# LoRA-A products of a down projection: four sequences per matmul in place of two, and the W0 sums moved between them

## The chip, the cores and the metric

The kernel runs on one core of a Trainium2 chip. The metric is the device time of one execution in microseconds (us); lower is better. The engines are called TensorE (PE in the rows, PEld for its loading of stationary operands), VectorE (DVE), ScalarE (ACT), GpSimd (POOL) and SyncE (SP; SPq is its queue of transfers).

## The reference

Eight sequences of 128 tokens with 512 features pass through two layers. The change is in the first, in a gated feed-forward part whose three projections each have an adapter (LoRA) of rank 16 that is picked per sequence; then come a linear layer W0 with eight adapters that are summed, and in the second layer a linear layer with a per-sequence mask, a routed set of 64 experts of rank 16, and two residual sums.

```python
def lora_add(base, inp, A, B):
    Ab = A[layer_idx][lora_indices]
    Bb = B[layer_idx][lora_indices]
    t = jnp.einsum('bri,bni->bnr', Ab, inp)
    return base + jnp.einsum('bor,bnr->bno', Bb, t) * SCALE
gate = lora_add(jnp.einsum('bnh,fh->bnf', x, W_gate), x, A_gate, B_gate)
up = lora_add(jnp.einsum('bnh,fh->bnf', x, W_up), x, A_up, B_up)
act = jax.nn.silu(gate) * up
down = lora_add(jnp.einsum('bnf,hf->bnh', act, W_down), act, A_down, B_down)
```

The W0 layer is `x @ W0.T + bias + sum over n of (x @ A_n.T) @ (c_n B_n).T`. The kernel adds the eight adapters' products to W0 itself ("W0 sums") and then multiplies once.

## The kernel before

Everything is kept with features on the 128 partitions and the 8 x 128 = 1024 tokens in the columns; a "half" is 512 tokens (four sequences), a "pair" 256 tokens (two). To keep the precision of float32, each operand is split into a rounded high part and a low part (the rest), and `mm3` makes a product of three matmuls: high x high (L1150), high x low (L1151), low x high (L1152). ScalarE writes high parts and VectorE low parts. The order of each engine's work is written out by hand; engines meet through semaphores only.

In order: gate and up projections over 11 tiles of 128 of the 1376 inner features (the last has 96 rows), each tile's halves going through Silu and a product into `act`; then the stage of the change; then the down projection (`wd_hl`, 10 tiles, 240 matmuls of 512 columns) and its last tile, whose 96 feature rows share their 128 partitions with 32 rows of masked LoRA products; then W0, and the second layer.

The stage of the change makes the products of `A_down` with `act`. For each pair of sequences (`p`) and each inner tile (`f`) a stack of 128 columns, `ad_st`, is the stationary operand: three copies of the 32 high columns (two sequences of rank 16) and one block of 32 low columns. GpSimd makes them from `ad_raw` in `split_ad` between its loads for the gate and up tiles. Two matmuls of 256 columns (L1302) send the high and the low part of `act` through it, and all 11 tiles add up in one PSUM bank per pair, banks 4 to 7. Partitions 0 to 31 then hold the high product, 96 to 127 the product of the low columns. For two pairs at a time ScalarE copies the former to `td_raw` (`td_copy`), VectorE adds the latter (`td_add`), masks out each sequence's foreign rows (`td_mask`), and both split the result into the last rows of `act` (`td_high`, `td_low`).

Between the pairs, TensorE makes the four blocks of the W0 sum (`la_hl`, `lb_hl`, 3 matmuls of 512 columns each, banks 0 and 1 in turn): blocks 0 and 1 behind pair 0, block 2 behind pair 1, block 3 behind pair 2. VectorE adds each to `w0_raw` (`w0_add`), ScalarE and VectorE split it (`w0_high`, `w0_low`).

The waits that matter: block k of W0 waits from k = 2 on until the block before last has been added (`w0_sum`, its bank is then free); the down projection's first tile waits for all four W0 sums before its first half (banks 0 to 3) and for both `td_add` before its second half (banks 4 to 7), 12 matmuls later. SyncE loads tile f of the down weights (from 2 on) when tile f - 2 has been split, and starts the loads of the masks (1 MB each) when the last A product is done (`td_ready`).

Of the kernel before, what the change touches and what calls it, by code (L numbers as in the profile page):

```python
# [28 lines left out]
F32 = mybir.dt.float32  # L29
F32R = mybir.dt.float32r  # L30
I32 = mybir.dt.int32
ALU = mybir.AluOpType
# [3 lines left out]
P = 128  # L36
BATCH, SEQ, D = 8, 128, 512
T = BATCH * SEQ
KD = D // P
HALF = T // 2  # L40
PAIR = 2 * SEQ
NPAIR = BATCH // 2
F = 1376
FT = -(-F // P)
FPAD = FT * P
F_LAST = F - (FT - 1) * P
RANK = 16
# [7 lines left out]
PREP = 5  # L55
ADD_AFTER = (2, 3, 5, 6, 9)
WC_RAW = 4
W0_AFTER = ((0, 1), (2,), (3,), ())
LAST_AFTER = (3, 5, 7)
NEG = -3.0e38  # L60
WARM_UP = 7
# [13 lines left out]
def build(nc, x_t, small_in, mask_w, w_gu, w_dn, a_gu, a_dn, b_three, b_gu, b_dn,  # L75
          lora_a, lora_b, w0_t, w1_t, bias1, wr_t, a_moe, b_moe, consts, out):
    with ExitStack() as ctx:
# [5 lines left out]
        def at(name, shape, dtype, offset):  # L83
            return nc.alloc_sbuf_tensor_at(name, shape, dtype, offset=base + offset)
# [7 lines left out]
        R_AD = R_S + 4 * KB  # L92
# [43 lines left out]
        b_other = at("b_other", [P, NPAIR, 2, P], F32R, R_ACT + 24 * KB)  # L136
        w_last_raw = at("w_last_raw", [P, KD, 2, P], F32, R_ACT + 28 * KB)

        ad_st = at("ad_st", [P, FT * NPAIR, 4, 32], F32R, R_AD)
        ad_raw = at("ad_raw", [P, BATCH, FT, RANK], F32, R_AD + 22 * KB)  # L140
        wd_raw = at("wd_raw", [P, 2, D], F32, R_T + 4 * KB)
        wd_hl = at("wd_hl", [P, 2, 2, D], F32R, R_X + 16 * KB)
# [99 lines left out]
        def ranks(b):  # L242

            return slice(RANK * (b % 2), RANK * (b % 2) + RANK)
# [16 lines left out]
        def evicted(f, s):  # L261

            return FIRST_EVICTED.index((f, s)) if (f, s) in FIRST_EVICTED else 2 * f + 2 + s
# [5 lines left out]
        def _(sp):  # L269
# [64 lines left out]

            load_wd(2)
            load_wd(3)
            sp.wait_ge(td_ready, NPAIR)
            load_mask(0)
            sp.dma_start(w1_raw[:], w1_t).then_inc(dma_cond_w, 16)
            load_mask(1)  # L340
# [49 lines left out]
        @block.gpsimd  # L390
        def _(pool):
            def load_a(g):
                for b in (4 * g + 2, 4 * g + 3):
                    adapter = pool.value_load(itok_all[0:1, b:b + 1], min_val=0, max_val=ADAPTERS - 1)
                    pool.dma_start(a_raw[:, b].rearrange("q k m r -> q (k m r)"),
                                   a_gu[bass.ds(adapter, 1)]).then_inc(dma_a_pool[g], 16)

            pool.wait_ge(dma_small, 16)
            load_a(0)
            nc.gpsimd.tensor_scalar(itok_first[:], itok_own, RANK, None, ALU.mult).then_inc(row_step, 1)  # L400
            pool.wait_ge(row_step, 1)
            nc.gpsimd.tensor_tensor(row_of[:], row_sb, itok_first[:].unsqueeze(1).broadcast_to([P, FT, NPAIR]),
                                    ALU.add).then_inc(row_step, 1)
            pool.wait_ge(row_step, 2)

            def load_b_first(g):

                for p in (2 * g, 2 * g + 1):
                    nc.gpsimd.indirect_dma_start(
                        b_first[0:F_LAST, p].rearrange("q u m f -> q (u m f)"), None, b_three,  # L410
                        bass.IndirectOffsetOnAxis(ap=row_of[0:F_LAST, 0, p:p + 1], axis=0)).then_inc(dma_b_first[g], 16)

            def load_b(f):

                for p in range(NPAIR):
                    nc.gpsimd.indirect_dma_start(  # L416
                        b_raw[f % 2][0:F_LAST, p].rearrange("q m f -> q (m f)"), None, b_gu,
                        bass.IndirectOffsetOnAxis(ap=row_of[0:F_LAST, f - 2, p:p + 1], axis=0)).then_inc(dma_b[f % 2], 16)

            def load_ad():  # L420
                for b in range(BATCH):
                    adapter = pool.value_load(itok_all[0:1, b:b + 1], min_val=0, max_val=ADAPTERS - 1)
                    pool.dma_start(ad_raw[:, b].rearrange("q f r -> q (f r)"),
                                   a_dn[bass.ds(adapter, 1)]).then_inc(dma_ad, 16)

            def split_ad(b):

                own = ad_st[:].rearrange("q (f p) c r -> q f p c r", p=NPAIR)[:, :, b // 2]
                nc.gpsimd.tensor_copy(own[:, :, 0:3, ranks(b)],
                                      ad_raw[:, b].unsqueeze(2).broadcast_to([P, FT, 3, RANK])).then_inc(ad_hi, 1)  # L430
                pool.wait_ge(ad_hi, b + 1)
                nc.gpsimd.tensor_tensor(own[:, :, 3, ranks(b)], ad_raw[:, b],
                                        own[:, :, 0, ranks(b)].bitcast(F32), ALU.subtract).then_inc(ad_lo, 1)

            load_b_first(0)
            load_a(1)
            pool.wait_ge(dma_x1[KD - 1], 16)
            load_b_first(1)
            for f in range(2, LAST):
                if f < 4:  # L440
                    pool.wait_ge(bf_lo, 3 * f - 3)
                else:
                    pool.wait_ge(b_hi, f - 3)
                    pool.wait_ge(b_lo, f - 3)
                load_b(f)
                if f == AD_LOADS_AFTER:
                    pool.wait_ge(up_ready, evicted(LAST, 1) + 1)
                    load_ad()
                if f == AD_SPLITS_AFTER[0]:
                    pool.wait_ge(dma_ad, 16 * BATCH)  # L450
                if f in AD_SPLITS_AFTER:
                    for b in range(2):
                        split_ad(2 * AD_SPLITS_AFTER.index(f) + b)
            pool.wait_ge(up_ready, 2 * FT)
            for p in range(NPAIR):
                nc.gpsimd.indirect_dma_start(
                    last_raw[F_LAST:P, p], None, b_dn,
                    bass.IndirectOffsetOnAxis(ap=row_of[0:P - F_LAST, 0, p:p + 1], axis=0)).then_inc(dma_bd, 16)
            def am_low(j):
                pool.wait_ge(am_hi, j + 1)  # L460
                nc.gpsimd.tensor_tensor(am_hl[:, j % AM_SLOTS, 1], am_raw[:, j % 2], am_hl[:, j % AM_SLOTS, 0].bitcast(F32),  # L461
                                        ALU.subtract).then_inc(am_lo, 1)

            def bm_low(o):
                pool.wait_ge(bm_hi, o + 1)
                nc.gpsimd.tensor_tensor(bm_hl[:, o % 2, 1], bm_raw[:, o % 2], bm_hl[:, o % 2, 0].bitcast(F32),
                                        ALU.subtract).then_inc(bm_lo, 1)

            for j in range(JT):
                am_low(j)  # L470
            for o in range(KD):
                bm_low(o)
# [3 lines left out]
        def _(act_e):  # L476
            def copy(out, in_):
                return nc.scalar.activation(out, in_, ACT.Copy)  # L478
# [200 lines left out]
                copy(w0_hl[:, 0, k], w0_raw[:, k]).then_inc(w0_hi, 1)  # L679

            def td_copy(g):
                act_e.wait_ge(td_ready, 2 * g + 2)
                copy(td_raw[F_LAST:P, 2 * g:2 * g + 2], ps[0:P - F_LAST, 4 + 2 * g:6 + 2 * g, 0:PAIR]).then_inc(td_copied, 1)

            def td_high(g):
                act_e.wait_ge(td_masked, g + 1)
# [88 lines left out]
        def _(dve):  # L775
# [154 lines left out]

            def td_add(g):
                dve.wait_ge(td_copied, g + 1)
                two = td_raw[F_LAST:P, 2 * g:2 * g + 2]
                nc.vector.tensor_tensor(two, two, ps[F_LAST:P, 4 + 2 * g:6 + 2 * g, 0:PAIR],
                                        ALU.add).then_inc(td_summed, 1)

            def td_mask(g):
                dve.wait_ge(td_summed, g + 1)
# [209 lines left out]
        def _(pe):  # L1148
# [138 lines left out]
            def act_part(f, h, lo, n):  # L1287
                at0 = f * 2 * T + h * T + lo
                return act[:, at0:at0 + n]
# [2 lines left out]
            pe.wait_ge(ad_lo, BATCH)  # L1292
            pe.wait_ge(glu_done, 2 * FT - 2)
            by_eviction = sorted(range(FT), key=lambda f: evicted(f, 1))
            for p in range(NPAIR):
                for f in by_eviction:
                    pe.wait_ge(act_hi, evicted(f, p // 2) + 1)
                    pe.wait_ge(act_lo, evicted(f, p // 2) + 1)
                    rows = slice(0, F_LAST if f == LAST else P)
                    stack = ad_st[rows, NPAIR * f + p].rearrange("p c r -> p (c r)")  # L1300
                    for h in range(2):
                        last = nc.tensor.matmul(ps[:, 4 + p, 0:PAIR], stack,  # L1302
                                                act_part(f, h, p * PAIR, PAIR)[rows],
                                                start=(f == by_eviction[0] and h == 0),
                                                stop=(f == by_eviction[-1] and h == 1))
                last.then_inc(td_ready, 1)
                if p == 0:
                    pe.wait_ge(lora_hi, 2)
                    pe.wait_ge(lora_lo, 2)
                    pe.wait_ge(glu_done, 2 * FT - 1)  # L1310
                for k in W0_AFTER[p]:
                    if k >= 2:
                        pe.wait_ge(w0_sum, k - 1)
                    cols = slice(k * P, k * P + P)
                    mm3(ps[:, k % 2], la_hl[:, 0, cols], la_hl[:, 1, cols], lb_hl[:, 0], lb_hl[:, 1], True,
                        True).then_inc(w0_ready, 1)


            pe.wait_ge(glu_done, 2 * FT)
# [235 lines left out]
```

## Time and profile before

| what | us |
|---|---|
| median of 3 runs | 356.58 (356.25 to 356.89) |
| profiled execution | 356.68 |
| its span, first to last instruction | 355.0 |
| TensorE busy | 351.1 (99%) |
| VectorE, ScalarE, GpSimd busy | 200.2, 143.6, 79.5 |

The profiled execution is 0.10 us above the median, and 1.7 us of it lie outside the span. In the rows below, times are from the span's start. A row that merges several instructions shows the shape of one of them (96 rows for 22 A products of which 20 have 128). Matmuls overlap: a duration goes from a matmul's start to its last result, and the next one starts long before that.

### The profile page before, as it was taken

The numbers are of one execution on the slowest core, as the hardware profiler recorded it, in microseconds if no ns is written. First come the engines' busy times: TensorE is split into PE (matmuls) and PEld (weight loads), VectorE is DVE, ScalarE is ACT, GpSimd is POOL, SyncE is SP. The second block draws the span as 40 slices with busy tenths as digits, with TensorE's granted clock in tenths as the row PEclk, the third lists the DMA queues.
The fourth block names the chain that finished last, engine by engine and source line by source line (L and its number), as shares of the span: only waits on it lengthen the run. The fifth ranks groups of instructions, "written<-read, shape, count | busy, mean of one in ns | idle before, by whom it ended". The sixth has DMA issues, their size and how long they took to land.

```text
span 355.0 us, 4760 instructions
## 1 busy us (share of the span) xinstructions
PE 351.1 (99%) x1744; PEld 298.3 (84%) x1744; DVE 200.2 (56%) x299; ACT 143.6 (40%) x194; POOL 79.5 (22%) x86
## 2 busy tenths in 40 slices
PE   8999999999999999999999999999999999999996
PEld 8899888888888888988888898888888888888886
DVE  4787665525542543576583575689888868501101
ACT  5676554423442432454463561566362443201100
POOL 2460647885420003000000000000041154002200
PEclk9999999999999999999999999999999999999999
DMA  6962334132210043398219009110052012101011
GB/s 216 320 169 87 114 130 136 50 115 92 78 37 0 0 173 119 97 361 316 62 30 277 35 6 398 70 39 22 2 177 61 0 59 80 41 30 61 30 59 59
DMA packets 14802, 37.31 MB, mean 105 GB/s; under 512 B 2272, under 2 KB 4224, under 8 KB 13504
## 3 DMA queue, kind: packets, MB, share of 16 engines
q1 hardware_dynamic: 11920, 31.21, 25.5%
q0 software_dynamic: 2432, 5.57, 5.4%
q10 hardware_dynamic: 432, 0.30, 0.3%
q8 instruction: 11, 0.18, 0.2%
q14 instruction: 7, 0.06, 0.0%
HBM read 34.97 MB, written 2.10 MB: 104 GB/s over the span
## 4 chain that ended last, share of the span: by engine, by line
PE 99%; DVE 0%; issue 0%
PE ps L1150 29%; PE ps L1151 29%; PE ps L1152 29%; PE ps L1172 3%; PE ps L1302 3%; PE ps L1393 1%; PE ps L1380 1%; PE ps L1180 1%; PE ps L1187 1%; PE ps L1195 1%; PE ps L1191 1%; PE ps L1227 1%; PE ps L1402 0%; PE ps L1411 0%; DVE x L1143 0%
## 5 line engine op out<-in xcount | busy, mean ns | idle before, releaser
L1150 PE MATMUL ps<-x_hl,w_hl 128*128 128x512 f32 x144 | 56.5, 392 | 0.0
L1151 PE MATMUL ps<-x_hl,w_hl 128*128 128x512 f32 x144 | 56.4, 392 | 0.0
L1152 PE MATMUL ps<-x_hl,w_hl 128*128 128x512 f32 x144 | 56.0, 389 | 0.0
L461 POOL TENSOR_TENSOR am_hl<-am_raw,am_hl 128x512 fp32r<-128x512 f32 x8 | 11.0, 1387 | 136.8 <-ACT am_hl L478 136.8
L416 POOL DMA_INDIRECT b_raw<-b_gu,row_of x32 | 32.7, 1022 | 26.0 <-DVE b_st L777 17.8
L797 DVE TENSOR_TENSOR glu<-glu,ps 128x512 f32<-128x512 f32 (+1 forms) x22 | 15.0, 686 | 34.2 <-PE ps L1172 32.5
L478 ACT ACTIVATE act<-glu 128x512 f32 (+2 forms) x22 | 13.9, 631 | 47.6 <-DVE glu L797 44.4
L1152 PEld LDWEIGHTS ps<-x_hl,w_hl 128*128 128x128 f32 x144 | 27.0, 188 | 5.9
L1150 PEld LDWEIGHTS ps<-x_hl,w_hl 128*128 128x128 f32 x144 | 27.2, 189 | 4.8
L1150 PE MATMUL ps<-act,wd_hl 128*128 128x512 f32 x80 | 31.1, 389 | 0.0
L1151 PE MATMUL ps<-act,wd_hl 128*128 128x512 f32 x80 | 31.1, 389 | 0.0
L1152 PE MATMUL ps<-act,wd_hl 128*128 128x512 f32 x80 | 31.1, 389 | 0.0
L1151 PEld LDWEIGHTS ps<-x_hl,w_hl 128*128 128x128 f32 x144 | 27.2, 189 | 4.3
L1151 PE MATMUL ps<-hg,bm_hl 128*128 128x512 f32 (+1 forms) x72 | 26.3, 365 | 0.0
L1152 PE MATMUL ps<-hg,bm_hl 128*128 128x512 f32 (+1 forms) x72 | 26.3, 365 | 0.0
L1150 PE MATMUL ps<-hg,bm_hl 128*128 128x512 f32 (+1 forms) x72 | 26.3, 365 | 0.0
L1150 PE MATMUL ps<-c_hl,am_hl 128*128 128x512 f32 x64 | 25.3, 395 | 0.0
L1152 PE MATMUL ps<-c_hl,am_hl 128*128 128x512 f32 x64 | 25.0, 390 | 0.0
L1151 PE MATMUL ps<-c_hl,am_hl 128*128 128x512 f32 x64 | 24.9, 389 | 0.0
L777 DVE TENSOR_TENSOR act<-glu,act 128x512 f32 (+2 forms) x22 | 15.7, 718 | 16.3 <-ACT act L478 14.3
L984 DVE TENSOR_TENSOR wc_raw<-wc_raw,w_raw 128x2048 f32<-128x2048 f32 x8 | 18.3, 2291 | 8.9 <-ACT wc_raw L629 8.9
L1138 DVE TENSOR_TENSOR x<-ps,x 128x512 f32<-128x512 f32 x7 | 4.8, 691 | 31.8 <-PE ps L1152 31.8
(151 smaller groups left out, 741.5 us busy)
## 6 DMA issues: line engine op xcount, KB each, us to landing
wc_raw<-mask_w SPq DMA_DIRECT2D x8, 1024.0 KB, 7.4
w_raw<-w_gu SPq DMA_DIRECT2D x8, 512.0 KB
wd_raw<-w_dn SPq DMA_DIRECT2D x10, 256.0 KB
w_raw<-w_t SPq DMA_DIRECT2D x2, 1024.0 KB, 7.7
x<-x_t SPq DMA_DIRECT2D x2, 1024.0 KB, 6.7
am_raw<-a_moe SPq DMA_DIRECT2D x8, 256.0 KB, 2.6
bm_raw<-b_moe SPq DMA_DIRECT2D x4, 512.0 KB, 3.7
x_raw<-x_t SPq DMA_DIRECT2D x7, 256.0 KB, 5.1
```

What stands on the lines that cost most here:

```text
L416: nc.gpsimd.indirect_dma_start(b_raw[f % 2][0:F_LAST, p].rearrange("q m f -> q (m f)"), None, b_gu, bass.IndirectOffsetOnAxis(ap=row_of[0: ...
L461: nc.gpsimd.tensor_tensor(am_hl[:, j % AM_SLOTS, 1], am_raw[:, j % 2], am_hl[:, j % AM_SLOTS, 0].bitcast(F32), ALU.subtract).then_inc(am_l ...
L478: return nc.scalar.activation(out, in_, ACT.Copy)
L777: return nc.vector.tensor_tensor(out, whole, high.bitcast(F32), ALU.subtract)
L797: nc.vector.tensor_tensor(glu[rows, slot], glu[rows, slot], ps[rows, bank], ALU.mult).then_inc(glu_done, 1)
L984: nc.vector.tensor_tensor(wc[:], wc[:], w1_raw[:], ALU.add).then_inc(wc_added, 1)
L1138: nc.vector.tensor_tensor(x2[:, o, half], ps[:, 4 + n % 4], x2[:, o, half], ALU.add)\
L1150: nc.tensor.matmul(out, w_high, m_high, start=start, stop=False)
L1151: nc.tensor.matmul(out, w_high, m_low, start=False, stop=False)
L1152: return nc.tensor.matmul(out, w_low, m_high, start=False, stop=stop)
L1172: last = nc.tensor.matmul(ps[0:cols, bank, h * PAIR:h * PAIR + PAIR], stack[0:F_LAST, 2 * s + h, m, 0:cols], t_st[0:F_LAST, 2 * s + h, m], ...
L1302: last = nc.tensor.matmul(ps[:, 4 + p, 0:PAIR], stack, act_part(f, h, p * PAIR, PAIR)[rows], start=(f == by_eviction[0] and h == 0), stop= ...
```

## The change

The A products are made for a half (four sequences) at a time. A stack now holds 64 high and 64 low columns, with no copies, and a matmul sends 512 columns through it: 2 halves x 11 tiles x 2 parts = 44 matmuls in place of 88. The high products of four sequences are on partitions 0 to 63 of one bank, the low ones on 64 to 127; two banks (4 and 5) are used in place of four. `td_copy` and `td_add` take each pair out of its own 32 partitions and 256 columns, so each is two instructions of 32 x 256 in place of one of 32 x 512. The W0 blocks follow a table: 0 and 1 behind the first half, block 2 behind four tiles of the second half, block 3 behind seven.

```diff
-W0_AFTER = ((0, 1), (2,), (3,), ())
+W0_AT = {(0, FT - 1): (0, 1), (1, 3): (2,), (1, 6): (3,)}
...
-        ad_st = at("ad_st", [P, FT * NPAIR, 4, 32], F32R, R_AD)
+        ad_st = at("ad_st", [P, FT, 2, 2, BATCH // 2 * RANK], F32R, R_AD)
...
-            sp.wait_ge(td_ready, NPAIR)
+            sp.wait_ge(td_ready, 2)
...
-                own = ad_st[:].rearrange("q (f p) c r -> q f p c r", p=NPAIR)[:, :, b // 2]
-                nc.gpsimd.tensor_copy(own[:, :, 0:3, ranks(b)],
-                                      ad_raw[:, b].unsqueeze(2).broadcast_to([P, FT, 3, RANK])).then_inc(ad_hi, 1)
+                own = ad_st[:, :, b // 4, :, RANK * (b % 4):RANK * (b % 4) + RANK]
+                nc.gpsimd.tensor_copy(own[:, :, 0], ad_raw[:, b]).then_inc(ad_hi, 1)
                 pool.wait_ge(ad_hi, b + 1)
-                nc.gpsimd.tensor_tensor(own[:, :, 3, ranks(b)], ad_raw[:, b],
-                                        own[:, :, 0, ranks(b)].bitcast(F32), ALU.subtract).then_inc(ad_lo, 1)
+                nc.gpsimd.tensor_tensor(own[:, :, 1], ad_raw[:, b], own[:, :, 0].bitcast(F32),
+                                        ALU.subtract).then_inc(ad_lo, 1)
...
-                act_e.wait_ge(td_ready, 2 * g + 2)
-                copy(td_raw[F_LAST:P, 2 * g:2 * g + 2], ps[0:P - F_LAST, 4 + 2 * g:6 + 2 * g, 0:PAIR]).then_inc(td_copied, 1)
+                act_e.wait_ge(td_ready, g + 1)
+                for h in range(2):
+                    done = copy(td_raw[F_LAST:P, 2 * g + h], ps[32 * h:32 * h + 32, 4 + g, h * PAIR:h * PAIR + PAIR])
+                done.then_inc(td_copied, 1)
...
-                two = td_raw[F_LAST:P, 2 * g:2 * g + 2]
-                nc.vector.tensor_tensor(two, two, ps[F_LAST:P, 4 + 2 * g:6 + 2 * g, 0:PAIR],
-                                        ALU.add).then_inc(td_summed, 1)
+                for h in range(2):
+                    own = td_raw[F_LAST:P, 2 * g + h]
+                    done = nc.vector.tensor_tensor(own, own, ps[64 + 32 * h:96 + 32 * h, 4 + g, h * PAIR:h * PAIR + PAIR],
+                                                   ALU.add)
+                done.then_inc(td_summed, 1)
...
-            for p in range(NPAIR):
-                for f in by_eviction:
-                    pe.wait_ge(act_hi, evicted(f, p // 2) + 1)
-                    pe.wait_ge(act_lo, evicted(f, p // 2) + 1)
+            for g in range(2):
+                for n, f in enumerate(by_eviction):
+                    pe.wait_ge(act_hi, evicted(f, g) + 1)
+                    pe.wait_ge(act_lo, evicted(f, g) + 1)
                     rows = slice(0, F_LAST if f == LAST else P)
-                    stack = ad_st[rows, NPAIR * f + p].rearrange("p c r -> p (c r)")
+                    stack = ad_st[rows, f, g].rearrange("p c r -> p (c r)")
                     for h in range(2):
-                        last = nc.tensor.matmul(ps[:, 4 + p, 0:PAIR], stack,
-                                                act_part(f, h, p * PAIR, PAIR)[rows],
-                                                start=(f == by_eviction[0] and h == 0),
-                                                stop=(f == by_eviction[-1] and h == 1))
-                last.then_inc(td_ready, 1)
...
+                        last = nc.tensor.matmul(ps[:, 4 + g], stack, act_part(f, h, g * HALF, HALF)[rows],
+                                                start=(n == 0 and h == 0), stop=(n == FT - 1 and h == 1))
+                    if n == FT - 1:
+                        last.then_inc(td_ready, 1)
+                    for k in W0_AT.get((g, n), ()):
...
```

On TensorE, at the start of the stage, the order before was this (`ad_st` are the stacks, `la_hl` and `lb_hl` the W0 adapters; block 3 of W0 and the row of pair 3 follow below):

```order
L1302 MATMUL ps<-act,ad_st 128x256 x22
L1150 MATMUL ps<-lb_hl,la_hl 128x512
L1151 MATMUL ps<-lb_hl,la_hl 128x512
L1152 MATMUL ps<-lb_hl,la_hl 128x512
L1150 MATMUL ps<-lb_hl,la_hl 128x512
L1151 MATMUL ps<-lb_hl,la_hl 128x512
L1152 MATMUL ps<-lb_hl,la_hl 128x512
L1302 MATMUL ps<-act,ad_st 128x256 x22
L1150 MATMUL ps<-lb_hl,la_hl 128x512
L1151 MATMUL ps<-lb_hl,la_hl 128x512
L1152 MATMUL ps<-lb_hl,la_hl 128x512
L1302 MATMUL ps<-act,ad_st 128x256 x22
```

And now, in the same place (all lines of TensorE's part have moved down by three):

```order
L1305 MATMUL ps<-act,ad_st 128x512 x22
L1153 MATMUL ps<-lb_hl,la_hl 128x512
L1154 MATMUL ps<-lb_hl,la_hl 128x512
L1155 MATMUL ps<-lb_hl,la_hl 128x512
L1153 MATMUL ps<-lb_hl,la_hl 128x512
L1154 MATMUL ps<-lb_hl,la_hl 128x512
L1155 MATMUL ps<-lb_hl,la_hl 128x512
L1305 MATMUL ps<-act,ad_st 128x512 x8
L1153 MATMUL ps<-lb_hl,la_hl 128x512
L1154 MATMUL ps<-lb_hl,la_hl 128x512
L1155 MATMUL ps<-lb_hl,la_hl 128x512
L1305 MATMUL ps<-act,ad_st 128x512 x6
```

Before, 22 + 22 + 22 + 22 short matmuls had 6, 3 and 3 of W0 between them; now 22 + 8 + 6 + 8 long ones have the same 6, 3 and 3 between them. In both the last A products are followed at once by the down projection.

On VectorE, from the W0 sums on, the order before was this (`w_raw` is `w0_raw` here; L929 is `w0_add`, L934 `td_add`, L941 `td_mask`, L777 a low part):

```order
L929 TENSOR_TENSOR w_raw<-w_raw,ps 128x512 x2
L777 TENSOR_TENSOR wd_hl<-wd_raw,wd_hl 128x512
L934 TENSOR_TENSOR td_raw<-td_raw,ps 32x512
L929 TENSOR_TENSOR w_raw<-w_raw,ps 128x512
L941 TENSOR_TENSOR td_raw<-td_raw,const_sb 32x512
L929 TENSOR_TENSOR w_raw<-w_raw,ps 128x512
L777 TENSOR_TENSOR wd_hl<-wd_raw,wd_hl 128x512
L934 TENSOR_TENSOR td_raw<-td_raw,ps 32x512
```

And now:

```order
L930 TENSOR_TENSOR w_raw<-w_raw,ps 128x512 x2
L778 TENSOR_TENSOR wd_hl<-wd_raw,wd_hl 128x512
L936 TENSOR_TENSOR td_raw<-td_raw,ps 32x256 x2
L930 TENSOR_TENSOR w_raw<-w_raw,ps 128x512
L944 TENSOR_TENSOR td_raw<-td_raw,const_sb 32x512
L930 TENSOR_TENSOR w_raw<-w_raw,ps 128x512
L778 TENSOR_TENSOR wd_hl<-wd_raw,wd_hl 128x512
L936 TENSOR_TENSOR td_raw<-td_raw,ps 32x256 x2
```

No instruction of VectorE changes its place; the two sums of products become two instructions each. On ScalarE the same happens to the two copies.

## Rows read from the trace of the kernel before

**Rows 1.** The page: busy sums, and TensorE's slices with its granted clock

```profile
PE 351.1 (99%) x1744; PEld 298.3 (84%) x1744; DVE 200.2 (56%) x299; ACT 143.6 (40%) x194; POOL 79.5 (22%) x86
...
PE   8999999999999999999999999999999999999996
...
PEclk9999999999999999999999999999999999999999
```

**Rows 2.** Waits of TensorE: total us, times, longest

```profile
PE ps L1180 <- DVE warm L817: 1.2, 1, 1.2
```

**Rows 3.** Timeline of TensorE, stage of the change: start, us, what

```profile
137.51 2.80 PE L1302 MATMUL ps<-act,ad_st 96*128 96x256 f32 x22
140.15 0.40 PE L1150 MATMUL ps<-lb_hl,la_hl 128*128 128x512 f32 x1
...
141.31 0.39 PE L1152 MATMUL ps<-lb_hl,la_hl 128*128 128x512 f32 x1
141.53 2.80 PE L1302 MATMUL ps<-act,ad_st 96*128 96x256 f32 x22
144.17 0.40 PE L1150 MATMUL ps<-lb_hl,la_hl 128*128 128x512 f32 x1
...
144.87 2.79 PE L1302 MATMUL ps<-act,ad_st 96*128 96x256 f32 x22
147.49 0.40 PE L1150 MATMUL ps<-lb_hl,la_hl 128*128 128x512 f32 x1
...
148.19 2.79 PE L1302 MATMUL ps<-act,ad_st 96*128 96x256 f32 x22
150.81 0.40 PE L1150 MATMUL ps<-act,wd_hl 128*128 128x512 f32 x1
```

**Rows 4.** Timeline of TensorE, first of 45 short matmuls and the one behind

```profile
16.77 0.28 PE L1150 MATMUL ps<-x_hl,w_last 128*128 128x256 f32 x1
...
22.17 0.40 PE L1150 MATMUL ps<-x_hl,w_hl 128*128 128x512 f32 x1
```

**Rows 5.** Down projection's matmuls: ns min/median/max, first and last start

```profile
L1150 PE MATMUL ps<-act,wd_hl x80: 389/389/396, 150.8 to 204.6; 128*128 128x512 f32 x80
...
L1152 PE MATMUL ps<-act,wd_hl x80: 389/389/389, 151.3 to 205.0; 128*128 128x512 f32 x80
```

**Rows 6.** Timeline of VectorE: second W0 sum, second sum of products

```profile
142.20 0.69 DVE L929 TENSOR_TENSOR w_raw<-w_raw,ps 128x512 f32<-128x512 f32 x1 [0.37 <-PE ps L1152]
...
151.63 0.69 DVE L934 TENSOR_TENSOR td_raw<-td_raw,ps 32x512 f32<-32x512 f32 x1 [1.95 <-ACT td_raw L478]
```

**Rows 7.** Timeline of ScalarE, early: two copies of 256 columns in a row

```profile
7.10 0.71 ACT L478 ACTIVATE w_hl<-w_raw 128x256 fp32r<-128x256 f32 x2
```

**Rows 8.** Timeline of VectorE, early: two operations of 256 columns in a row

```profile
7.84 0.75 DVE L777 TENSOR_TENSOR w_hl<-w_raw,w_hl 128x256 fp32r<-128x256 f32 x2
```

**Rows 9.** Copies and sums of the products (columns as in rows 5)

```profile
L478 ACT ACTIVATE td_raw<-ps x2: 585/585/585, 144.4 to 151.0; 32x512 f32<-32x512 f32 x2
L934 DVE TENSOR_TENSOR td_raw<-td_raw,ps x2: 694/694/694, 145.0 to 151.6; 32x512 f32<-32x512 f32 x2
```

**Rows 10.** Timeline of ScalarE: high parts of the third and fourth down tiles

```profile
156.54 0.63 ACT L478 ACTIVATE wd_hl<-wd_raw 128x512 fp32r<-128x512 f32 x1 [2.34 <-PE ps L1152]
...
161.98 0.63 ACT L478 ACTIVATE wd_hl<-wd_raw 128x512 fp32r<-128x512 f32 x1 [2.81 <-PE ps L1152]
```

**Rows 11.** Timeline of SyncE's queue: loads of down tiles, the first mask

```profile
143.56 6.54 SPq L324 DMA_DIRECT2D wd_raw<-w_dn  x2
151.01 0.33 SPq L333 DMA_DIRECT2D wc_raw<-mask_w  x1
```

**Rows 12.** The page, transfers: KB each, median us from issue to landing

```profile
wc_raw<-mask_w SPq DMA_DIRECT2D x8, 1024.0 KB, 7.4
```

**Rows 13.** GpSimd's copies into the stacks (columns as in rows 5)

```profile
L429 POOL CAST ad_st<-ad_raw x8: 620/631/1067, 62.4 to 90.0; 128x528 fp32r<-128x528 f32 x8
```

More of the change, by code:

```diff
@@ L1301, in _ @@
                     for h in range(2):
-                        last = nc.tensor.matmul(ps[:, 4 + p, 0:PAIR], stack,
-                                                act_part(f, h, p * PAIR, PAIR)[rows],
-                                                start=(f == by_eviction[0] and h == 0),
-                                                stop=(f == by_eviction[-1] and h == 1))
-                last.then_inc(td_ready, 1)
[L1307 to L1316, printed above, removed]
+                        last = nc.tensor.matmul(ps[:, 4 + g], stack, act_part(f, h, g * HALF, HALF)[rows],
+                                                start=(n == 0 and h == 0), stop=(n == FT - 1 and h == 1))
@@ new lines, in _ @@
+                    if n == FT - 1:
+                        last.then_inc(td_ready, 1)
+                    for k in W0_AT.get((g, n), ()):
+                        if k == 0:
+                            pe.wait_ge(lora_hi, 2)
+                            pe.wait_ge(lora_lo, 2)
+                            pe.wait_ge(glu_done, 2 * FT - 1)
+                        if k >= 2:
+                            pe.wait_ge(w0_sum, k - 1)
+                        cols = slice(k * P, k * P + P)
+                        mm3(ps[:, k % 2], la_hl[:, 0, cols], la_hl[:, 1, cols], lb_hl[:, 0], lb_hl[:, 1], True,
+                            True).then_inc(w0_ready, 1)
```

## The prediction

> **What bounds the kernel now.** I read the page first. The slices show TensorE busy for nine tenths or more of all but the first and the last fortieth of the span, at a granted clock of full speed (2.4 GHz), and the sums give it 351.1 of 355.0 us [rows 1]. The waits of TensorE come next: the only one in the program is 1.2 us at the very start [rows 2]. So the time is the length of TensorE's stream of matmuls. A change pays by shortening that stream, and it costs only where it makes TensorE wait. All other engines are priced by one question: do they still deliver before TensorE asks?
>
> The part that is changed is read from the order of time on TensorE [rows 3]. The reader is to look at the starts, not at the durations: matmuls overlap, and the distance from one start to the next is what each adds to the stream. The stage begins at 137.51 and the down projection follows at 150.81, so it takes 13.30 us. In it four groups of 22 matmuls of 256 columns take 2.64, 2.64, 2.62 and 2.62 us (140.15 - 137.51, and so on), in all 10.52 us for 88, or 0.1195 us each. The twelve matmuls of 512 columns that sum W0 take 1.38 + 0.70 + 0.70 = 2.78 us, or 0.232 us each.
>
> The same two prices stand elsewhere. 45 matmuls of 256 columns fill the time from 16.77 to 22.17, 0.120 us each [rows 4]. The 240 matmuls of the down projection begin at 150.8 and the last begins at 205.0, so 54.2 / 239 = 0.2268 us each for 512 columns [rows 5]. Two matmuls of 256 thus cost 0.239 us and one of 512 costs 0.227: 12 to 13 ns are lost per extra instruction, although the columns that pass are the same.
>
> **The change part by part.**
>
> *The A products.* Removed: 88 x 0.1195 = 10.52 us. Added: 44 of 512 columns. Their price in this place isn't in the trace of before; from below it is 0.2268 (down projection), from above 0.232 (the W0 matmuls of this stage, which stand behind short matmuls). I take 0.2268, since 44 in long rows are nearer to the down projection's long row, which reads the same activations: 44 x 0.2268 = 9.98 us. Gain 0.54 us; by the upper price 44 x 0.232 = 10.21, gain 0.31.
>
> *The W0 sums.* Twelve matmuls as before, moved between long matmuls. By the same price 12 x 0.2268 = 2.72 in place of 2.78 us, gain 0.06; from the other side, none.
>
> The stage becomes 56 x 0.2268 = 12.70 us, so the down projection starts at 137.51 + 12.70 = 150.21 in place of 150.81: 0.60 us. The bounds are 0.31 and 0.60.
>
> *A rule against it.* The trace says that a matmul of 256 columns costs 0.1195 us and one of 512 costs 0.2268 [rows 3, 5]. The Trainium skill (TensorE: Matmul & The Clock Gate, "Back-to-back issue gap") puts the distance of isolated matmuls at columns / 2.4 GHz plus about 2.5 ns, which is 109 and 216 ns. By that estimate 88 x 109.2 - 44 x 215.8 ns leaves a gain of only 0.11 us, since the cost of an instruction would be 2.5 ns and not 12. The rows are of this kernel and I go by them.
>
> *TensorE's waits in the stage.* The new schedule, by 0.2268 a piece: the first 22 end at 142.50, W0 blocks 0 and 1 at 143.86, eight A matmuls at 145.67, block 2 at 146.36, six at 147.72, block 3 at 148.40, eight at 150.21. Three waits could bind.
>
> Block 2 waits for the first W0 sum on VectorE. The last matmul of block 0 starts at 142.96 and takes 0.39, so the sum can run from about 143.4 to 144.1; TensorE asks at 145.67. The second sum follows by 144.8, and block 3 asks at 147.72. One such sum of before started 0.50 us after its matmuls (142.20 against 141.31 + 0.39) [rows 3, 6]; even so there is a microsecond left.
>
> The down projection waits for all four W0 sums. The fourth is behind the first half's sum of low and high products, the third W0 sum and a masking on VectorE. ScalarE copies the first half after its rounding of W0 block 0 (some 0.6 us), from about 144.75. Each copy is now two of 32 x 256 in place of one of 32 x 512. For two copies of 256 columns back to back the trace has 0.71 us [rows 7], for two VectorE operations of 256 columns 0.75 us [rows 8]; the single ones of before took 0.585 and 0.694 [rows 9]. So copies to 145.45, sums to 146.25; the third W0 sum waits for its matmuls (146.52) and ends at 147.25, the mask at 147.95, and the fourth sum runs from 148.6 to 149.3. TensorE asks at 150.21: 0.9 us to spare.
>
> The second token half of the first down tile waits for the second sum of products. Before: copy at 151.01, sum from 151.63 to 152.32 [rows 6, 9], and TensorE asked twelve matmuls after 150.81, at 153.5. Now: the last A matmul starts at 149.98 and ends at 150.37, copies to 151.12, sums to 151.9; TensorE asks at 150.21 + 2.72 = 152.93. A microsecond is left. What is behind these on VectorE (masking, the low parts of W0, the second tile's split) ends about 0.3 us earlier than before, so ScalarE's split of the third tile, at 156.54 before [rows 10], is still ended by the matmuls of the first tile. If all cover were gone, the two extra copies and sums would cost 2 x (0.13 + 0.06) = 0.38 us.
>
> *SyncE's queue.* The load of the third tile of the down weights waits for the first tile's low part, which is queued behind the second W0 sum on VectorE: it was issued at 143.56 and moves to about 145.5 [rows 11]. Its reader comes at 156 [rows 10], ten us later. The fourth tile's load ended its issue at 150.10 and keeps that time, while the first mask, at 151.01 before, moves to about 150.4, since it waits for the last A matmul. So three transfers of 1 MB follow at 0.3 us distance in place of 0.9. A transfer of 1 MB landed 7.4 us after its issue [rows 12]; the fourth tile's split began at 161.98 before [rows 10], about 161.4 now, so even behind a whole one it comes in time. Cost nothing.
>
> *GpSimd.* Eight copies write 176 in place of 528 elements, at 0.63 us each, all before 91 us [rows 13], when TensorE waits for nothing [rows 2]. Saved there, nothing on the path.
>
> The sum: profiled execution 356.68 us with a span of 355.0; span after 354.4, execution 356.1. The median of the three runs is 356.58, 0.1 below the profiled one, and becomes 356.0 us.
>
> **The rivals.**
>
> *Cost goes by columns.* Were the loss not per instruction in this place, the 512s would cost 0.232 like the W0 matmuls next to them, or twice a 256, 0.239. That gives 0.31 us, or nothing: 356.27 to 356.58. For it speak only the 0.232 of W0 in this stage; against it, that these stand right behind short ones, and that the down projection of the same activations has 0.2268 for 239 distances. The Trainium skill's rule above lies between the two, at 356.47.
>
> *The td sums come late.* The one mechanism that ends slower: TensorE stops at the second half of the first down tile until the sum of the products is there. If copies and sums didn't shrink with their columns, four in a row would take 2 x 0.585 + 2 x 0.694 = 2.56 us, the sum would be there at 153.0 and TensorE would lose 0.1 us: 356.1. It decides against the change (more than 0.6 lost) only if the chain takes 3.2 us from 150.37, and reaches "slower" at 357.3 with 3.9 us. Before it took 1.35. Nothing in the rows of 256 columns points there.
>
> *Nothing measurable.* What this kernel can tell from no change is about 0.2%, 0.7 us. My 0.6 us (0.17%) lies just inside. It needs no other mechanism: the forecast itself lands in this case, and the three runs of before spread by 0.64 us.
>
> **How the numbers follow.** The forecast's mechanism (stream shortened by 0.5 to 0.6 us, no new wait) gets 0.84; cost by columns 0.10; a late sum 0.06, of which 0.04 ends slower. Of the 0.84 the scatter of a median around -0.17% puts about a third, 0.27, beyond -0.2%. So faster 0.27, same 0.69 (0.57 + 0.10 + 0.02), slower 0.04. The range: 0.4 us of scatter below the forecast gives 355.6; above, cost by columns with no gain gives 356.6.
>
> **What would show it.** In the profile after: distances of 0.227 us among the 44; a stage of 12.7 us up to the first matmul of the down projection; no wait of TensorE but the one at the start; the second pair of sums ending a microsecond before the thirteenth down matmul; 44 fewer matmuls in the count. The prediction is wrong if TensorE's waits name the td sums or W0, if the 512s stand 0.232 or further apart, or if the stage shortens by 0.6 us and the span doesn't.

## The result, and the profile after

| | before | changed |
|---|---|---|
| median of 16 runs each, us | 356.47 (356.25 to 357.00) | 355.95 (355.57 to 357.39) |
| profiled execution, its span, us | 356.68, 355.0 | 355.78, 354.1 |
| start of the stage, us | 137.51 | 137.11 |
| the stage, up to the first down matmul, us | 13.30 | 12.81 |
| the first ten down tiles, us | 54.43 | 54.40 |

The ratio of the changed kernel to the one before is 0.9983, 95% interval 0.9976 to 0.9991: 0.5 us less, or 0.17%. The interval lies below 1, but the gain is inside the 0.2% that the prediction took as the least that can be told from no change. A second set of runs of the same kernel (below) gave 0.9990, 0.9977 to 1.0003, which can't be told from no change at all. The time alone says little here; the trace says more, since the stage is 12.81 or 12.82 us long in all four profiles in which it is the changed kernel's.

TensorE's time by stretch in the changed kernel: before the stage, the stage, the ten down tiles, the rest (columns: us, busy us and count of TensorE, of its weight loads, VectorE, ScalarE, GpSimd, granted clock, share and GB/s of transfers):

```profile
0.00:137.11 137.11, 135.92 (x684) 115.95 (x685) 72.88 (x100) 61.91 (x95) 54.71 (x70) 1.00 0.34 111
137.11:149.92 12.81, 12.81 (x58) 10.52 (x57) 6.88 (x11) 5.17 (x9) 3.48 (x4) 1.00 0.46 143
149.92:204.32 54.40, 54.40 (x241) 45.05 (x240) 33.74 (x30) 26.64 (x25) 0.00 (x0) 1.00 0.50 177
204.32:354.10 149.78, 147.06 (x721) 123.80 (x719) 88.34 (x160) 50.05 (x67) 20.58 (x12) 1.00 0.19 71
```

And of the kernel before, in the same stretches:

```profile
0.00:137.51 137.51, 136.31 (x685) 116.70 (x686) 73.50 (x100) 61.93 (x95) 55.40 (x70) 1.00 0.35 111
137.51:150.81 13.30, 13.30 (x102) 12.78 (x101) 6.71 (x10) 5.00 (x8) 3.48 (x4) 1.00 0.47 140
150.81:205.24 54.43, 54.43 (x242) 45.05 (x241) 33.57 (x29) 26.47 (x24) 0.00 (x0) 1.00 0.50 176
205.24:355.00 149.76, 147.04 (x721) 123.79 (x719) 86.44 (x160) 50.17 (x67) 20.61 (x12) 1.00 0.20 71
```

The spans differ by 0.9 us, and the reader is to see that only 0.49 of it is the change: the stage is shorter by 0.49, everything behind it has the same length to 0.03, and 0.40 lies before the stage, in code that the change doesn't alter on TensorE. There it comes in the first 7 us, in which TensorE takes up work as the first loads arrive. Over the profiles of this study that start of the stage lies anywhere from 137.1 to 137.9 us. The medians are over 16 runs each, and their difference, 0.52, agrees with the stage; in the second set it is only 0.21 (356.51 - 356.30), so that agreement is partly luck.

The stage on TensorE, to be set beside [rows 3]:

```profile
137.11 5.21 PE L1305 MATMUL ps<-act,ad_st 96*128 96x512 f32 x22
142.16 0.39 PE L1153 MATMUL ps<-lb_hl,la_hl 128*128 128x512 f32 x1
...
143.52 2.02 PE L1305 MATMUL ps<-act,ad_st 96*128 96x512 f32 x8
145.38 0.39 PE L1153 MATMUL ps<-lb_hl,la_hl 128*128 128x512 f32 x1
...
146.07 1.52 PE L1305 MATMUL ps<-act,ad_st 128*128 128x512 f32 x6
147.43 0.39 PE L1153 MATMUL ps<-lb_hl,la_hl 128*128 128x512 f32 x1
...
148.11 1.98 PE L1305 MATMUL ps<-act,ad_st 128*128 128x512 f32 x8
149.92 0.39 PE L1153 MATMUL ps<-act,wd_hl 128*128 128x512 f32 x1
```

The four groups of A products take 5.05, 1.86, 1.36 and 1.81 us, 10.08 in all (10.52 before), and the W0 blocks 1.36, 0.69 and 0.68, 2.73 in all (2.78 before). TensorE waits for nothing but the start, as before [rows 2]:

```profile
PE ps L1183 <- DVE warm L818: 1.2, 1, 1.2
```

The copies and sums of the products, beside [rows 9], and when the second pair of them ran (first ScalarE's, then VectorE's timeline):

```profile
L477 ACT ACTIVATE td_raw<-ps x4: 372/373/376, 144.5 to 150.5; 32x256 f32<-32x256 f32 x4
L936 DVE TENSOR_TENSOR td_raw<-td_raw,ps x4: 420/424/427, 145.3 to 151.3; 32x256 f32<-32x256 f32 x4
```

```profile
150.12 0.76 ACT L477 ACTIVATE td_raw<-ps 32x256 f32<-32x256 f32 x2 [1.13 <-PE ps L1305]
```

```profile
148.31 0.69 DVE L930 TENSOR_TENSOR w_raw<-w_raw,ps 128x512 f32<-128x512 f32 x1 [0.63 <-PE ps L1155]
...
150.91 0.86 DVE L936 TENSOR_TENSOR td_raw<-td_raw,ps 32x256 f32<-32x256 f32 x2 [1.19 <-ACT td_raw L477]
```

The fourth W0 sum ends at 149.00, 0.92 us before the down projection asks. The second sum of products ends at 151.77, and TensorE asks twelve matmuls after 149.92, at 152.64: 0.87 us to spare.

### The profile page after: what moved, and what is told of

Its sections match the earlier page's. It is cut to its first block, busy times and chain, and to the rows that moved or that the text cites. A ratio compares the mean times of both kernels' runs of the same rounds, so it can differ in the third digit from the quotient of the medians.

```text
span 354.1 us, 4654 instructions
## 1 busy us (share of the span) xinstructions
PE 350.2 (99%) x1700; PEld 295.3 (83%) x1700; DVE 201.8 (57%) x301; ACT 143.8 (41%) x196; POOL 78.8 (22%) x86
## 4 chain that ended last, share of the span: by engine, by line
PE 99%; DVE 0%; issue 0%
PE ps L1153 29%; PE ps L1154 29%; PE ps L1155 29%; PE ps L1175 3%; PE ps L1305 3%; PE ps L1395 1%; PE ps L1382 1%; PE ps L1190 1%; PE ps L1183 1%; PE ps L1194 1%; PE ps L1198 1%; PE ps L1230 1%; PE ps L1404 0%; PE ps L1413 0%; DVE x L1146 0%
```

## Experiments

Two theories. Theory 1, the prediction's: a matmul costs some 12 ns beyond its columns, and 44 fewer of them are the whole gain. Theory 2: the number of matmuls carries little, and the gain comes from what else changed (the stacks, the W0 places, lighter copies on GpSimd). Each run is compared with the kernel before on the same chip; since the start of an execution scatters by more than the effects, the lengths of the stage and of the ten down tiles are read from the traces.

| run | median us | ratio to before (95%) | stage us | down tiles us |
|---|---|---|---|---|
| short_products | 356.48 | 0.9996 (0.9988 to 1.0005) | 13.32 | 54.43 |
| w0_moved_only | 356.49 | 0.9996 (0.9987 to 1.0005) | 13.32 | 54.43 |
| down_short | 359.50 | 1.0093 (1.0070 to 1.0116) | 12.81 | 57.59 |
| w0_last | 358.19 | 1.0043 (1.0028 to 1.0058) | 14.61 | 54.50 |
| late_sums | 357.23 | 1.0019 (1.0009 to 1.0030) | 12.82 | 55.28 |
| full_last_tile | 356.34 | 0.9993 (0.9981 to 1.0004) | 12.72 | 54.40 |
| changed_again | 356.30 | 0.9990 (0.9977 to 1.0003) | 12.82 | 54.40 |
| full_last_late | 355.77 | 0.9978 (0.9966 to 0.9989) | 12.72 | 54.40 |

**short_products: the new stacks with 88 matmuls.**

```diff
                     for h in range(2):
-                        last = nc.tensor.matmul(ps[:, 4 + g], stack, act_part(f, h, g * HALF, HALF)[rows],
-                                                start=(n == 0 and h == 0), stop=(n == FT - 1 and h == 1))
+                        for q in range(2):
+                            last = nc.tensor.matmul(ps[:, 4 + g, q * PAIR:q * PAIR + PAIR], stack,
+                                                    act_part(f, h, g * HALF + q * PAIR, PAIR)[rows],
+                                                    start=(n == h == q == 0), stop=(n == FT - 1 and h == q == 1))
```

> The changed kernel with its 44 A products of 512 columns each sent as two of 256 through the same stack; layout, W0 blocks, copies and sums as in the changed kernel. Theory 1 (each matmul costs some 12 ns beyond its columns, and the count of instructions is the whole gain): the stage is 13.3 us again (88 x 0.1195 + 12 x 0.232), the time 0.5 us above the changed kernel, at that of the kernel before (ratio 0.999 to 1.001). Theory 2 (the count carries little, the gain comes from the new stacks, the spread W0 blocks or the lighter GpSimd copies): the stage stays at 12.8 to 12.9 us and the time within 0.1 us of the changed kernel (ratio 0.9985).

The stage is 13.32 us and the time is that of before. On TensorE's timeline:

```profile
137.61 5.44 PE L1306 MATMUL ps<-act,ad_st 96*128 96x256 f32 x44
142.89 0.40 PE L1153 MATMUL ps<-lb_hl,la_hl 128*128 128x512 f32 x1
...
149.02 2.07 PE L1306 MATMUL ps<-act,ad_st 128*128 128x256 f32 x16
150.93 0.40 PE L1153 MATMUL ps<-act,wd_hl 128*128 128x512 f32 x1
```

44 short ones take 5.28 us (142.89 - 137.61), 0.120 each, as in [rows 3, 4]. With all other parts of the change in place, the gain is gone. Theory 2 falls for the stage. Each matmul has a weight load of its own in these kernels, so the count of matmuls is the count of loads too.

**w0_moved_only: the kernel before with the W0 blocks at their new places.**

```diff
-W0_AFTER = ((0, 1), (2,), (3,), ())
+W0_AT = {(1, FT - 1): (0, 1), (2, 7): (2,), (3, 2): (3,)}
```

(pair and tile behind which the blocks stand; the loop asks this table after each tile)

> The kernel before with only the W0 blocks moved to the places they have in the change (behind 44, 60 and 72 of its 88 short A products). Theory 1: nothing is shortened, the stage is 13.3 us (13.25 to 13.35), ratio 0.999 to 1.001. Theory 2: part of the gain is here, the stage shorter by 0.2 us or more.

```profile
137.49 5.44 PE L1302 MATMUL ps<-act,ad_st 96*128 96x256 f32 x44
...
150.81 0.40 PE L1150 MATMUL ps<-act,wd_hl 128*128 128x512 f32 x1
```

13.32 us, nothing gained. Together with short_products this leaves the count of matmuls, each with its load.

**down_short: the same price in another place, 240 times.**

```diff
-                        last = mm3(ps[:, 4 * s + o], wd_hl[:, f % 2, 0, cols], wd_hl[:, f % 2, 1, cols],
-                                   act_part(f, 0, s * HALF, HALF), act_part(f, 1, s * HALF, HALF), f == 0, False)
+                        for q in range(2):
+                            at0 = s * HALF + q * PAIR
+                            last = mm3(ps[:, 4 * s + o, q * PAIR:q * PAIR + PAIR], wd_hl[:, f % 2, 0, cols],
+                                       wd_hl[:, f % 2, 1, cols], act_part(f, 0, at0, PAIR), act_part(f, 1, at0, PAIR),
+                                       f == q == 0, False)
```

> The changed kernel with the 240 matmuls of 512 columns of the down projection (first ten tiles) each sent as two of 256. Theory 1: 480 x 0.1195 in place of 240 x 0.2268 us, so 2.9 us longer: 358.9 us, ratio 1.007. A fixed cost of 2.5 ns per matmul (estimate from the Trainium skill, TensorE: Matmul & The Clock Gate, Back-to-back issue gap) would make it 0.6 us longer: 356.6 us, ratio 1.000. Theory 2 expects no more than that.

From the first down matmul to the first of the last tile:

```profile
150.40 0.28 PE L1153 MATMUL ps<-act,wd_hl 128*128 128x256 f32 x1
...
207.99 0.28 PE L1153 MATMUL ps<-act,last_hl 128*128 128x256 f32 x1
```

57.59 us for 480, 0.1200 each, against 54.40 for 240, 0.2267 each: 3.19 / 240 = 13.3 ns for each matmul more. My 2.9 us was 0.3 short, mostly since I had put 0.1195 for a short one, and the median, 359.50 with a ratio of 1.0093, is above the 358.9 and 1.007 that I expected. The Trainium skill (TensorE: Matmul & The Clock Gate, "Back-to-back issue gap") has 2.5 ns for an isolated matmul at full clock; in this kernel, with every matmul on freshly loaded weights, the trace doesn't agree.

The same stretch of down_short as a row (columns as above; the second sum is that of the weight loads):

```profile
150.40:207.99 57.59, 57.59 (x481) 57.59 (x480) 33.73 (x30) 26.62 (x25) 0.00 (x0) 1.00 0.47 167
```

The loads are doubled like the matmuls, and with 256 columns they are busy for the whole stretch, where with 512 they were for 45.05 of 54.40 us. Whether the 13.3 ns belong to the matmul or to its load is therefore open: no run here changes the one without the other.

**w0_last: the spread taken away.**

```diff
-W0_AT = {(0, FT - 1): (0, 1), (1, 3): (2,), (1, 6): (3,)}
+W0_AT = {(0, FT - 1): (0, 1), (1, FT - 1): (2, 3)}
```

> The changed kernel with W0 blocks 2 and 3 both behind the last A product, not spread. Theory 1: TensorE's stream is as long as in the changed kernel, but it stops before the down projection until the fourth W0 sum is there, which on VectorE is behind the third sum and a masking of 0.69 us each: a stop of 1.4 to 1.7 us, the time at 357.3 to 357.7 us (ratio 1.002 to 1.004). Rival (the sums have time anyway, the place of the blocks is free): no stop, ratio 0.9985.

TensorE does stop, in front of the down projection (TensorE's and VectorE's timelines):

```profile
150.27 0.39 PE L1155 MATMUL ps<-lb_hl,la_hl 128*128 128x512 f32 x1
152.29 0.47 PE L1153 MATMUL ps<-act,wd_hl 128*128 128x512 f32 x1 [1.63 <-DVE w_raw L930]
152.59 0.40 PE L1154 MATMUL ps<-act,wd_hl 128*128 128x512 f32 x1
```

```profile
150.02 0.69 DVE L930 TENSOR_TENSOR w_raw<-w_raw,ps 128x512 f32<-128x512 f32 x1 [3.28 <-PE ps L1155]
150.74 0.69 DVE L944 TENSOR_TENSOR td_raw<-td_raw,const_sb 32x512 f32<-32x512 f32 x1
151.46 0.69 DVE L930 TENSOR_TENSOR w_raw<-w_raw,ps 128x512 f32<-128x512 f32 x1
```

The fourth sum is the third in VectorE's row and ends at 152.15. The wait is put at 1.63 us, inside the 1.4 to 1.7 that I expected, but the starts are further apart: 2.02 us from the last W0 matmul to the first down matmul in place of 0.23, and 0.30 to the next. Stage and down tiles are 1.9 us longer than in the changed kernel. The median is 1.9 us above that of changed_again and 2.2 above the first set, and at 358.19, a ratio of 1.0043, it lies beyond the 357.3 to 357.7 and 1.002 to 1.004 that I expected: the stop costs more than the wait that I priced. So the spread of the W0 blocks gains nothing by itself, but with blocks 2 and 3 both at the end the change would lose.

**late_sums: the second sum of products 1.5 us later.** Four more copies, to a place that nobody reads, add work and leave none out.

```diff
                 act_e.wait_ge(td_ready, g + 1)
+                for h in range(4 * g):
+                    copy(td_late[0:32, h], ps[32 * (h % 2):32 * (h % 2) + 32, 4 + g, 0:PAIR])
```

> The changed kernel with four more ScalarE copies of 32 x 256 (to a place that nobody reads) in front of the second pair of product copies, so that the second sum of products comes some 1.5 us later. Theory 1: in the changed kernel that sum ended at 151.8 and TensorE asked for it at 152.64, so 0.85 us of the delay are covered and TensorE loses 0.6 to 0.8 us: time 0.6 to 0.8 us above the changed kernel (ratio 1.000 to 1.001). Rival (the cover is not where the trace puts it): a loss of 1.3 us or more, or none at all.

VectorE's sums, and TensorE where it asks for them:

```profile
153.21 0.86 DVE L939 TENSOR_TENSOR td_raw<-td_raw,ps 32x256 f32<-32x256 f32 x2 [2.74 <-ACT td_raw L478]
```

```profile
153.17 0.39 PE L1158 MATMUL ps<-act,wd_hl 128*128 128x512 f32 x1
154.13 0.50 PE L1156 MATMUL ps<-act,wd_hl 128*128 128x512 f32 x1 [0.57 <-DVE td_raw L939]
154.46 0.40 PE L1157 MATMUL ps<-act,wd_hl 128*128 128x512 f32 x1
```

The place and the cover are where the trace of the changed kernel had them: 1.53 us of copies, of which about 0.8 are hidden. The down tiles take 0.88 us more than in the changed kernel, a little over the 0.6 to 0.8 I expected; the median is 0.9 us above changed_again and 1.3 above the first set, so the time agrees with the trace only as far as the medians of one kernel agree with each other. The ratio, 1.0019, is above the 1.000 to 1.001 that I expected.

**full_last_tile, full_last_late: all 128 rows in the last tile's products.** The changed kernel's A products took 10.08 us and not 9.98. The two groups that are too long, 5.05 for 22 and 1.86 for 8, begin with the last tile's matmuls, which have 96 rows. Here these send 128 rows, the extra ones zeros that GpSimd writes once.

```diff
-                    rows = slice(0, F_LAST if f == LAST else P)
+                    rows = slice(0, P)
...
+            nc.gpsimd.memset(act[F_LAST:P, (FT - 1) * 2 * T:FT * 2 * T].bitcast(F32), 0.0).then_inc(last_zero, 1)
```

> The changed kernel with the last inner tile's A products on all 128 rows (its 32 extra rows of stacks and activations are zeros), in place of 96 rows. In the changed kernel the eight A products behind W0 block 1, which begin with that tile, took 1.86 us in place of 1.81, and the first 22 took 5.05 in place of 4.99. If the 96-row matmuls cause it (theory A), the eight take 1.81 to 1.82 us here, the first 22 stay at 5.03 to 5.05, since short matmuls stand ahead of them, and the stage is 12.75 us. If it is transfers or other engines at work at that time (theory B), the eight still take 1.85 or more. The time is the changed kernel's within what can be measured either way.

TensorE's timeline in full_last_tile:

```profile
137.84 5.18 PE L1309 MATMUL ps<-act,ad_st 128*128 128x512 f32 x22
142.85 0.39 PE L1156 MATMUL ps<-lb_hl,la_hl 128*128 128x512 f32 x1
...
144.21 1.98 PE L1309 MATMUL ps<-act,ad_st 128*128 128x512 f32 x8
146.02 0.39 PE L1156 MATMUL ps<-lb_hl,la_hl 128*128 128x512 f32 x1
```

The eight take 1.81 us, as theory A has it. The 22 take 5.01, less than the 5.03 to 5.05 that I expected: the 96-row matmuls lengthen this group too, by 0.04 us, and what the short matmuls ahead of it add is only some 0.03 (5.01 against 22 x 0.2267 = 4.99). The stage is 12.72 us where I expected 12.75. The median of full_last_tile was no better than that of the changed kernel, and its stage began at 137.84, late among the profiles. GpSimd writes the zeros near 20 us in it. So the next run writes them near 60 us (at 63.0), with the changed kernel once more on the same chip.

> The changed kernel itself once more, beside the next one on the same chip: ratio 0.998 to 0.999 to the kernel before; in its trace the stage is again 12.81 us (12.78 to 12.84), while the stage's start can lie anywhere from 137.1 to 137.9 us, as in the runs so far, since the first loads scatter.

> The changed kernel with all 128 rows in the last inner tile's A products, the zeros written by GpSimd in the midst of the gate and up tiles (some 60 us) and not near the start. Theory A (a 96-row matmul makes the next ten stand further apart): stage 12.72 us, 0.09 less than the changed kernel, and no wait of TensorE from GpSimd's 1.8 us. Time: 0.1 us below the changed kernel if the stage is all, which is less than the interval; a median above the changed kernel by more than 0.4 us would mean that the extra work of GpSimd costs elsewhere.

TensorE's timeline in full_last_late:

```profile
137.29 5.18 PE L1309 MATMUL ps<-act,ad_st 128*128 128x512 f32 x22
...
150.01 0.39 PE L1156 MATMUL ps<-act,wd_hl 128*128 128x512 f32 x1
```

In changed_again the stage is 12.82 and began at 137.71; in full_last_late it is 12.72 and began at 137.29. full_last_late is the fastest of this study, 0.9978 of before (0.9966 to 0.9989), though its interval overlaps with that of the changed kernel in both sets. The shorter stage is shown; that the early zeros cost something is not, since the changed kernel without them began as late.

## Why the prediction was right, and where it missed

*The bound.* Right: TensorE waits in the changed kernel only at its start, for 1.2 us as before, and the stretches ahead of and behind the stage keep their lengths but for the start.

*The A products.* The direction and the cause are right (short_products). The step that missed is the price of a long matmul in this place: I predicted 44 x 0.2268 = 9.98 us, measured are 10.08, or 0.2291 each, between the two bounds. The gain of this term is 0.44 and not 0.54 us, a fifth less. From start to start, 25 of the 44 take 0.226 to 0.227 us, as predicted. The other 19, the first eleven and the eight behind W0 block 1, take 0.232 on average: my upper price, and my sign of being wrong, held for these. Both groups begin with the two 96-row matmuls of the last tile, and the first also stands behind short matmuls. The part of the short ones was in front of me, in the W0 matmuls behind short ones at 0.232, which I had used as the upper bound and put aside; it is some 0.03 us. The larger part, 0.09 us of the stage, comes from the 96-row matmuls (full_last_tile, full_last_late), and no row of before shows it: there all 96-row matmuls have 256 columns.

*The W0 sums.* 2.72 predicted, 2.73 measured.

*The sum.* The stage became 12.81 and not 12.70, the gain 0.49 and not 0.60 us. The predicted median, 356.0, was met with 355.95, and that closeness is luck. The gain of the stage was 0.11 us less than I said, and the median that I subtracted it from, 356.58 from three runs, was 0.11 above the 356.47 of all 16. Between the two sets of runs the medians of the same changed kernel differ by 0.35 us.

*The waits.* None bound, as I said, with 0.92 us to spare for the W0 sums (0.9 predicted) and 0.87 for the products (1.0 predicted). The difference in the latter is the price of two VectorE sums in a row, 0.86 us where I took 0.75 from [rows 8], and of the two copies, 0.76 for 0.71. late_sums and w0_last show that both waits are real and where they begin to cost.

*SyncE's queue and GpSimd.* The third down tile's load moved from 143.56 to 145.10, the first mask's from 151.01 to 150.19, right behind the fourth tile's load, and TensorE waited for neither. GpSimd's copies fell from 0.63 to 0.33 us each, and short_products, which has them too, gained nothing by it.

*The rivals.* Cost by columns is out: down_short prices a matmul, with its load, at 13.3 ns for each that is added while the columns stay the same. The 2.5 ns per matmul, which would have left a gain of 0.11 us, are out with it: the A products alone gained 0.44. The late sum exists as a mechanism, but in the changed kernel it is 0.87 us away from costing anything.

## What to carry to other kernels

Where one engine's stream is the time, count its instructions as well as its columns: read the distance between starts of long and of short matmuls from the same trace, and estimate from it what halving the count of the short ones gives back. Here it gave 0.44 of the 0.54 us so estimated, and the rest went to what stood ahead of the long ones. When such an effect is smaller than the scatter of whole executions, measure the stretch that was changed in the trace and check that the stretches around it keep their length. And when small jobs are placed between large ones, look at who takes them up next: the same six W0 matmuls, put together at the end, cost 1.9 us here.

## What the runs showed of the hardware

A matmul can cost time in what comes after it. Behind matmuls of 256 columns the next five of 512 start 0.228 to 0.236 us apart in place of 0.227, some 0.03 us in all (short_products, and the W0 matmuls of before). A pair of 96-row matmuls of 512 columns and the nine behind it, in the changed kernel, take 0.232 on average, some 0.06 us in all, and with 128 rows this is gone (1.86 to 1.81 us for eight). What in TensorE takes that time, and the 13 ns per matmul with its load, isn't settled by these runs.

A stop of TensorE costs more than the wait that the profile names: 0.57 us named and 0.88 lost in late_sums, 1.63 named and 1.9 lost in w0_last. The profile counts the wait from the last matmul's result, 0.39 us after its start, where the next would have started after 0.23; that is 0.16 us in both. The rest, 0.15 and 0.1, is that the first matmuls behind the stop start 0.30 to 0.33 and then some 0.24 us apart. The granted clock stayed at full speed in both runs, 1.00.

Two VectorE sums of 32 x 256 that start on other partitions took 0.86 us in a row, where two of 128 x 256 took 0.75 [rows 8], though each alone took 0.42 in both. The Trainium skill (VectorE: DVE Perf Modes, "Two Vector instructions with no wait between them") says that an instruction whose input starts in another quarter of the partitions than that of the last one which read the same memory begins only when all earlier ones have ended. The second sum reads PSUM 32 partitions further on than the first, and 0.86 is twice 0.42 and nearly nothing between; that agrees, though no run here tried it by itself. Reading PSUM is not the difference: two W0 sums in a row read it too, both from partition 0 on, and take 1.29 us where each alone takes 0.69, so they overlap (VectorE's timeline of the changed kernel):

```profile
143.14 1.29 DVE L930 TENSOR_TENSOR w_raw<-w_raw,ps 128x512 f32<-128x512 f32 x2 [3.68 <-PE ps L1155]
```
